# An attention and routed feed-forward layer: new order at both ends, own-tile ranks by a masked score row and column sums, variances on ScalarE

## The edit

- Ranks within the own tile: TensorE adds a large negative mask to the turned score row, so that VectorE's one comparison covers the tie order as well, and the column sums take the own tile in; the second VectorE operation goes. A second transpose puts the row before unmasked beside it, and ScalarE copies both (256 wide).
- The variance of the first layernorm is made by two ScalarE activations behind the squares in place of one VectorE operation.
- Beginning: of VectorE's preparations, only what the biases need stays ahead of the loop, the rest goes into step 2; in steps 1 to 3 VectorE takes 10, 8 and 6 heads of the product (6 before).
- End: other steps and another order for the last three sequences, other PSUM banks for the last two turns, and the last gate behind the turn.

```diff
--- before
+++ after
...
         if b == B - 3:
             usual["rows"] = {r + 10: [0], r + 11: [1, 2], r + 12: [3]}
-            usual["norm"], usual["put"] = {r + 14: rows}, {r + 15: rows}
+            usual["norm"] = usual["put"] = {r + 13: rows[0:3], r + 14: rows[3:4]}
...
-            usual["load"], usual["apply"], usual["turn"] = r + 3, r + 4, r + 5
-            usual["hidden"] = {r + 5: hidden[0:3], r + 6: hidden[3:5], r + 7: hidden[5:6], r + 8: hidden[6:8]}
+            usual["load"], usual["apply"], usual["gate"], usual["turn"] = r + 3, r + 3, r + 3, r + 4
+            usual["hidden"] = {r + 4: hidden[0:2], r + 5: hidden[2:3], r + 6: hidden[3:5], r + 7: hidden[5:6],
+                               r + 8: hidden[6:8]}
...
-            usual["scatter"], usual["load"], usual["apply"], usual["turn"] = {r + 1: tiles}, r + 1, r + 3, r + 5
-            usual["hidden"], usual["rows"] = {r + 5: hidden}, slots(rows, r + 6, 1)
+            usual["scatter"], usual["load"], usual["apply"], usual["turn"] = {r + 1: tiles}, r + 1, r + 2, r + 3
+            usual["hidden"], usual["gate"], usual["rows"] = {r + 5: hidden}, r + 5, slots(rows, r + 6, 1)
...
         if i < 4:
-            return H - 6
+            return (H, H - 10, H - 8, H - 6)[i]
         moves = len(due("scatter", i)) + len(due("put", i))
         return H - max(0, min(moves, 4) - 1) - len(due_batch("route", i))
...
+        def psT(b, a):
+            return {B - 2: [psQ, psF0], B - 1: [psQ, psKV]}.get(b, psF)[a]
...
                     pe.wait_ge(score_ready, T + 1)
-                    wait(pe, q_copied, min(i, NT - 1) + 1)
+                    pe.wait_ge(lat_copied, min(i, NT - 1) + 1)
+                    pe.wait_ge(kv_copied, min(i, NT))
                     wait(pe, row_copied, T)
-                    pe.matmul(psQ[:, 384:512], row_sb[:, T % YR, SCORE:SCORE + 1].broadcast_to([P, P]), ident[:],
-                              start=True, stop=True, is_transpose=True).then_inc(row_made, 1)
+                    if T % TB:
+                        pe.matmul(psKV[:, 384:512], row_sb[:, (T - 1) % YR, SCORE:SCORE + 1].broadcast_to([P, P]),
+                                  ident[:], start=True, stop=True, is_transpose=True)
+                    pe.matmul(psKV[:, 256:384], row_sb[:, T % YR, SCORE:SCORE + 1].broadcast_to([P, P]), ident[:],
+                              start=True, stop=False, is_transpose=True)
+                    pe.matmul(psKV[:, 256:384], ident_b[:], hide_b[:], start=False, stop=True).then_inc(row_made, 1)
...
+                    if b == B - 1:
+                        pe.wait_ge(row_copied, NT)
+                    else:
+                        wait(pe, plus_ready, b * KS - (1 if b == B - 2 else 0))
                     for s in range(KS):
...
                 T = tile(i, 0)
                 if T is not None:
                     project(T)
-                turn(i)
+                units = due("hidden", i)
+                if i < NT:
+                    turn(i)
                 if hidden_early(i):
-                    form_hidden(i)
+                    form_hidden(units)
                 form_rows(i)
-                if row_early(i):
-                    turn_score(i)
+                turn_score(i)
                 T = tile(i, 4)
                 if T is not None:
                     attention_out(T)
-                if not row_early(i):
-                    turn_score(i)
                 T = tile(i, 0)
...
-                if T is not None and T % TB:
...
-                    if n == 1:
+                    if n == 0:
                         wait(pe, rank_ready, b)
...
-                    for j in range(n):
-                        mm = pe.matmul(psR[:, j:j + 1], beats[:, T % 2, j * P:(j + 1) * P], ones_col[:],
+                    for j in range(n + 1):
+                        mm = pe.matmul(psR[:, j:j + 1], beats[:, T % 2, (n - j) * P:(n - j + 1) * P], ones_col[:],
                                        start=False, stop=(n == TB - 1), skip_group_check=True)
                     mm.then_inc(summed, 1)
-                if not hidden_early(i):
-                    form_hidden(i)
+                ahead = hidden_ahead(i)
+                if ahead and not hidden_early(i):
+                    if i >= NT:
+                        turn(i)
+                    form_hidden(units[:ahead])
                 T = tile(i, 3)
                 if T is not None:
                     sum_values(T)
+                if i >= NT:
+                    if not ahead:
+                        turn(i)
+                    form_hidden(units[ahead:])
...
                     act.wait_ge(row_made, T + 1)
-                    if T % TB == 0:
-                        wait(act, compared, T)
+                    wait(act, compared, T)
                     n = T % TB
-                    nc.scalar.activation(score_row[:, n * P:(n + 1) * P], psQ[:, 384:512], ACT.Copy
-                                         ).then_inc(row_copied, 1)
+                    width = 2 * P if n else P
+                    nc.scalar.activation(score_row[:, S - (n + 1) * P:S - (n + 1) * P + width],
+                                         psKV[:, 256:256 + width], ACT.Copy).then_inc(row_copied, 1)
...
                     nc.scalar.activation(square_junk[:], row_sb[:, T % YR, 0:D], ACT.Square,
                                          accum_out=squares1[:, T % 2:T % 2 + 1]).then_inc(squared1, 1)
+                    act.wait_ge(squared1, T + 1)
+                    wait(act, rstd_ready, T - 1)
+                    squares = squares1[:, T % 2:T % 2 + 1]
+                    nc.scalar.activation(var1[:, T % 2, 0:1], squares, ACT.Identity, scale=0.25 / D,
+                                         bias=var_offset[:, 0:1])
+                    nc.scalar.activation(var1[:, T % 2, 1:2], squares, ACT.Identity, scale=(1.0 + EPS / 4) / D,
+                                         bias=var_offset[:, 1:2]).then_inc(stats1_ready, 1)
...
+            for i in range(LASTS):
                 T = tile(i, 2)
-                if T is not None:
-                    exponents(T, H - HALF if tile(i, 4) is not None else 0, H)
+                halfway = HALF if T is not None and i >= 4 else 0
+                copy_sums(i)
+                if i < NT:
+                    copy_projections(i)
+                    copy_chosen(i)
+                    dense_rows(i)
+                    chosen_rows(i)
+                    copy_row(i)
+                    if hidden_early(i):
+                        activate_hidden(i)
+                    if halfway:
+                        exponents(T, 0, halfway)
+                    copy_residual(i)
+                    copy_values(i)
+                    square_rows(i)
+                    if T is not None:
+                        exponents(T, halfway, H)
+                else:
+                    copy_row(i)
+                    copy_residual(i)
+                    square_rows(i)
+                    if T is not None:
+                        copy_chosen(i)
+                        exponents(T, 0, H)
+                    dense_rows(i)
+                    chosen_rows(i)
+                    if T is None:
+                        copy_chosen(i)
...
+                for b in due_batch("gate", i):
                     wait(act, gate_summed, b)
                     nc.scalar.activation(gate_exp[:], chosen_x[:, b % 2, :, SCORE], ACT.Exp, scale=-1.0
@@ -615,7 +695,9 @@
...
-                    pool.tensor_tensor(rank_f[:], rank_part[:], ties[:, b % 2, :], ALU.add).then_inc(rank_added, 1)
+                    if b == 0:
+                        pool.wait_ge(index_step, TB + 3)
+                    pool.tensor_tensor(rank_f[:], rank_part[:], after_own[:], ALU.add).then_inc(rank_added, 1)
...
+            def form_gate(b):
+                dve.wait_ge(gate_exped, b + 1)
+                dve.tensor_scalar(gate_sum, gate_exp[:], 1.0, None, ALU.add).then_inc(gate_summed, 1)
+                dve.wait_ge(gate_summed, b + 1)
+                wait(dve, plus_ready, KS * b)
+                dve.reciprocal(gate[:], gate_sum).then_inc(gate_ready, 1)
+            def prepare_rest():
                 for a in range(KD):
-                    dve.tensor_tensor_reduce(out=router_junk[:], in0=wout_sb[:, a, 0:D], in1=router_sb[:],
...
+                dve.tensor_scalar(after_own[:], own_number.broadcast_to([P, TB]), -1.0, float(P - 1), ALU.mult, ALU.add
+                                  ).then_inc(index_step, 1)
...
+            dve.wait_ge(bias_loaded, 16)
+            later = bias_sb[:, BW:NB].rearrange("p (s e) -> p s e", e=E)[:, :, 0:D]
+            dve.tensor_reduce(bias_mean[:], later, AX.X, ALU.add).then_inc(bias_step, 1)
...
-            dve.wait_ge(bias_loaded, 16)
-            prepare()
+            dve.tensor_scalar(router_half, router_sb[:], router_mean[:], None, ALU.subtract).then_inc(router_step, 1)
+            dve.wait_ge(router_step, 4)
+            dve.wait_ge(bias_step, 3)
...
```

(120 more changed lines are left out.)

74 lines of the change are left out of this document (26 added, 48 removed).

## The computation

```python
# x: (8, 1024, 256); 16 heads of 16; latent width 64; feed-forward width 1024
q  = x @ Wq + bq
k, v = split((x @ Wdown + bdown) @ Wup + bup)            # per head
# q and k of one token are turned by the same angles (rope), which leaves q.k as it was
att = softmax(einsum('bthd,btgd->bthg', q, k) / sqrt(16))   # within one token: head against head
x = layernorm(x + einsum('bthg,btgd->bthd', att, v).reshape(B, T, D) @ Wout + bout)
scores = x @ w_router                                    # one number for each token
top, idx = top_k(scores, 512)                            # half of each sequence of 1024; ties by index
h = gelu(x[idx] @ W1 + b1)
x[idx] += sigmoid(top) * (h @ W2 + b2)
x = layernorm(x)
```

## The kernel as it stood

| | before |
|---|---|
| median time (3 runs, 875.07 to 875.25) | 875.14 us |
| the profiled execution's own time | 874.41 us |
| its span in the trace | 872.6 us |
| granted TensorE clock, mean of full speed | 0.961 |
| PE busy (TensorE matmul) | 750.6 us, 86% |
| DVE busy (VectorE) | 762.2 us, 87% |
| ACT busy (ScalarE) | 621.9 us, 71% |
| POOL busy (GpSimd) | 697.0 us, 80% |

### Its profile

How to read it: one execution, slowest core, us unless ns; L and a number is a source line. 1 busy time by engine, 2 the same in 40 slices (tenths; PEclk the granted TensorE clock), 3 DMA queues, 4 the chain that set the end, 5 groups by cost and what they waited for, 6 DMA issues and landing times. The chain is left out here.

```text
span 872.6 us, 14801 instructions
## 1 busy us (share of the span) xinstructions
PE 750.6 (86%) x4363; PEld 585.4 (67%) x4363; DVE 762.2 (87%) x863; ACT 621.9 (71%) x2908; POOL 697.0 (80%) x359
## 2 busy tenths in 40 slices
PE   7477877676999999998999899989999899989793
PEld 4266766575767776777667776777677766775653
DVE  7999999999999999999999999999999999992100
ACT  2478877667787788868987688868887788675331
POOL 4368888888878899889988899989988998933612
PEclk9799889979999999999999999999999999989997
DMA  2300000101000111101111101110101101011100
GB/s 66 119 13 25 25 26 24 37 21 55 25 24 33 56 37 31 44 26 56 38 37 37 56 26 40 35 62 31 37 31 34 59 31 35 22 37 39 65 13 24
DMA packets 30328, 33.43 MB, mean 38 GB/s; under 512 B 4850, under 2 KB 27488, under 8 KB 30248
## 3 DMA queue, kind: packets, MB, share of 16 engines
q1 hardware_dynamic: 24874, 23.22, 8.4%
q0 software_dynamic: 4608, 8.48, 2.8%
q10 hardware_dynamic: 766, 0.79, 0.3%
HBM read 15.61 MB, written 21.10 MB: 42 GB/s over the span
## 5 line engine op out<-in xcount | busy, mean ns | idle before, releaser
L660 POOL TENSOR_TENSOR qk_prod<-q_sb,kv_sb 128x4096 f32<-128x4096 f32 (+3 forms) x64 | 510.8, 7982 | 23.9 <-ACT kv_sb L542 15.3
L393 PE MATMUL psO<-ident,pv_prod 128*128 128x128 f32 x2048 | 264.6, 288 | 74.6 <-DVE pv_prod L774 74.3
L476 ACT ACTIVATE expo<-logits,neg_max 128x16 f32<-128x16 f32 x1024 | 299.4, 297 | 38.1 <-DVE neg_max L757 37.8
L393 PEld LDWEIGHTS psO<-ident,pv_prod 128*128 128x128 f32 x2048 | 242.4, 149 | 102.6 <-issue 83.2
L774 DVE TENSOR_TENSOR pv_prod<-psD,kv_sb 128x2048 f32<-128x2048 f32 x128 | 287.2, 2285 | 2.2
L754 DVE TENSOR_REDUCE logits<-qk_prod 128x256 f32<-128x4096 f32 x64 | 282.5, 4414 | 6.8 <-issue 6.2
L476 ACT ACTIVATION_READ_ACCUMULATOR expo<-logits,neg_max 128x1 f32 x1024 | 195.2, 191 | 0.0
L370 PE MATMUL psF<-chosenT,w_sb 128*128 128x512 f32 x256 | 117.6, 604 | 2.9 <-ACT chosenT L503 2.9
L383 PE MATMUL psF<-w_sb,hidT 128*128 128x256 f32 x512 | 115.4, 379 | 0.0
L383 PEld LDWEIGHTS psF<-w_sb,hidT 128*128 128x128 f32 x512 | 94.8, 190 | 14.9
L611 POOL TENSOR_TENSOR row_sb<-var,minus_half 128x2 f32<-128x2 f32 x64 | 46.0, 719 | 70.1 <-DVE var L827 69.7
(11 more groups left out here) (110 smaller groups left out, 858.4 us busy)
## 6 DMA issues: line engine op xcount, KB each, us to landing
xT_sb<-xT SPq DMA_DIRECT2D x64, 128.0 KB, 2.1
out<-out_sb SPq DMA_DIRECT2D x64, 128.0 KB, 2.0
chosen_x<-chosen_dram SPq DMA_DIRECT2D x32, 130.0 KB, 2.5
w_sb<-W SPq DMA_DIRECT2D x2, 1024.0 KB, 6.3
chosen_dram<-row_sb,route POOLq DMA_INDIRECT x64, 2.3
out<-plus_sb,target POOLq DMA_INDIRECT x32, 2.5
wq_sb<-Wq ACTq DMA_DIRECT2D x1, 257.0 KB, 3.2
wout_sb<-Wout ACTq DMA_DIRECT2D x1, 256.0 KB, 4.7
```

The source lines that it names most:

```text
L393: mm = pe.matmul(psO[:, a * P:(a + 1) * P], pv_prod[:, g * D + a * P:g * D + (a + 1) * P], ident[:], start=(g == 0 and a == 0), stop=(g == ...
L476: e = nc.scalar.activation(expo[:, u, h * H:(h + 1) * H], logits[:, u, h * H:(h + 1) * H], ACT.Exp, bias=neg_max[:, u, h:h + 1], accum_out ...
L660: pool.tensor_tensor(products(T, 0, hp), heads(q_sb[:, T % QR, 0:hp * DH], 0, hp), keys(T, 0, hp), ALU.mult).then_inc(qk_pool, 1)
```

## Timing with the edit

Change in run time: +0.27%.

| | before | after |
|---|---|---|
| median time | 875.06 us | 877.15 us |
| ratio after to before, 95% interval | | 1.0027 (1.0015 to 1.0038) |
| the profiled execution's span | 872.6 us | 874.4 us |
| VectorE busy (DVE) | 762.2 us | 729.7 us |
| ScalarE busy (ACT) | 621.9 us | 654.9 us |

The account below looks back on a forecast made before the run. The prediction took VectorE to set the pace through the middle. Gains of 30 us (middle), 6 (beginning) and 5 (end) made 41 us, so 834 us; with 3 us for friction 837 us, between 825 and 854.

Parts of the forecast that it names:

- VectorE sets the pace through the middle, so work taken from it is time: Middle of the kernel: VectorE, nine tenths or more busy in nearly every slice, sets the pace; relieving it gains 30 us.
- the forecast's 30 us: Middle: 24 us from 33 us of VectorE work removed, plus some 6 us of its wait for ScalarE's squares.
- some 6 us were to go: Middle: of VectorE's 10.4 us wait for ScalarE's squares, some 6 us gained, other late inputs taking a part.
- ScalarE and TensorE still have gaps.: Middle: ScalarE's two small added activations and TensorE's two small added matmuls a tile meet engines that still have gaps.
- The rival: Every tile: TensorE's value sums end last, VectorE waits, time stays at some 878 us; chance of a slower kernel 0.04.
- The beginning: Start of kernel: fewer preparations ahead and ten VectorE heads bring the first reduction near 17 us, gaining 6 us.
- The end: End of kernel: earlier rank adds, gate's table load out of the way, variance and row off VectorE's queue; 5 us gained.

## Looking back

### Why the prediction was wrong

The forecast was 837 us; measured were 877.15 us, against 875.06 before (ratio 1.0027).

**The main cause.** What VectorE was relieved of did not become time, because in five of the eight steps of each sequence, those around the hidden layer of the sequence before, VectorE does not set the pace alone. There a ring does: VectorE's reduction, ScalarE's exponentials, residual, squares and variance, GpSimd's power, score and next product, and again the reduction, with TensorE's score row feeding ScalarE in the middle. The change lengthened that ring in two places: 0.5 us of variance on ScalarE (from the start of the squares to the next exponential 0.39 us before, 0.91 after), and the score row, which goes ahead of the output projection and through the bank that the value projection needs. The five steps went from 59.4 to 63.9 us a sequence and ate what the rest had won: the beginning 9.0 us, the steps without feed-forward 6.0 us, the end 1.4 us. The row's way is the larger part: with its wait and its place in the order undone the kernel took 864.5 us, 12.7 less, and putting the variance back on VectorE as well gained nothing more (864.4).

**The step that failed: "VectorE sets the pace through the middle, so work taken from it is time".** It was read from the page's slices, where VectorE stood at nine tenths or more nearly everywhere. In these five steps it stood so inside a ring. Where ScalarE had slack it held, though smaller than the forecast's 30 us over some 60 tiles, 0.5 us each: the first 15 steps without feed-forward fell by 0.39 us each, and so did the three light steps of each sequence (36.3 to 35.1 us). Of VectorE's waits some 6 us were to go; they rose from 17.7 to 52.0 us. The term of 30 us for the whole middle came out as -6.0 us in the first stretch and +18.1 us in the rest (17.2 + 0.9). Nor was it only the price of row and variance: with both undone, and only VectorE's own-tile operation (20.3 us) still gone, the middle (3rd to 64th reduction) took 724.1 us, 723.1 before, and VectorE waited 23.3 us for ScalarE's squares in place of 10.4.

**"ScalarE and TensorE still have gaps."** They had, but in the wrong steps and as an average: ScalarE was busy 71% of the span before. In one step behind the last score of a sequence it was busy 9.11 of 10.66 us before, and 13.19 of 13.89 us after. That its time counts there is shown: with the gelu replaced by a plain copy, which takes four table loads of 1.28 us a sequence from ScalarE and nothing from any other engine, the changed kernel took 857.4 us, 19.8 us less (its output is then not the layer's). With the variance alone moved to ScalarE, in the kernel before, the five steps grew by 1.2 us and the kernel took 872.5 us, 3 us less than before for 23 us of VectorE's work and wait.

**The row's way was not looked at.** With the rows turned into the bank of the value sums instead, so that the value projection no longer waits, the changed kernel took 866.9 us; with the old order besides, 864.5 us. With the variance alone put back on VectorE it took 870.9 us; with rows and variance both undone 864.4 us, the five steps at 60.2 us. Undone alone, each gives back 2.4 us of the 4.5 us that a sequence lost, together 3.7 us: two causes that overlap in part. What holds the last 0.8 us, and with it the rest of the middle's gain, stays open.

**The rival** named TensorE as what would end last, at 878 us, inside a chance of 0.04 for a slower kernel. That its time was right to a microsecond is chance, for the mechanism was at best half right: the added work of TensorE and ScalarE did eat the gain, but by the row's place in the order and by ScalarE's chain and in two steps of eight, not by late value sums in every tile; TensorE's idle time ahead of those sums fell from 74.6 to 53.0 us, and of the 52.0 us that VectorE waited, 28.3 were for ScalarE's exponentials and none, by name, for TensorE.

**The beginning** was right in direction and too small: 6 us foreseen, 9.0 us measured. The first reduction came 12 us earlier (27.57 to 15.54; near 17 was foreseen), and 3 us of that were gone again by the third, behind the moved preparations and the products of the next two steps. The forecast counted the number of preparations. By the trace, most of the 12 us came from two long ones, which took 6.19 and 5.03 us while GpSimd's first two products ran, and 0.95 and 0.42 us clear of those products after: 9.9 us together. Why they were long no run shows, and the second reads another operand now.

**The end** was too large: 5 us foreseen, 1.4 us measured. GpSimd's wait ahead of the ranks did go (2.45 to 0.25 us), but the row those ranks need was copied behind a gelu, so the rank add came only 0.6 us earlier after the last reduction (36.6 to 36.0 us). The last hidden units started 1.6 us earlier (58.4 to 56.8 us after it); that they then stood still for 1.47 us, behind ScalarE's norms of the sequence before, left the rows of the last sequence 1.4 us early.

### What to carry to other kernels

Before counting work taken from the busiest engine as time, cut the trace into steps and look at each kind: in a balanced pipeline the busiest engine (here VectorE, 658.5 of 684.0 us between 60 and 744 us, 96%) may be paced by a ring that includes the engine to which the work is about to go. The price of moved work is read where the receiver is full, not from its mean; and a result that goes through another engine's buffer brings a wait into that buffer's next use, so the order of two instructions and the bank they use belong into the sum. Parts that cost are worth undoing one by one and together: here each helped alone (864.5 us with the row's way undone, 870.9 with the variance's), but both together no more than the row's alone (864.4).

### What the runs showed of the hardware

Two activations on 128x1 values took 0.295 and 0.278 us, as long as one on 128x16 (0.295 us mean): on ScalarE a tiny operation costs like a small one. The Trainium skill, page "ScalarE: Activation LUTs", section "What ACT_TABLE_LOAD costs", gives about 280 ns plus 0.83 ns an element for an activation with a pointer bias; by these rows the trace agrees.

The VectorE operation that they replaced was busy 0.213 us, but beside the wait for the squares (10.4 us in 60 tiles) it cost VectorE little time: between its start and that of the next reduction lay 0.13 us (528.88 and 529.01). So 0.13 us of work on one engine became 0.5 us on another. The Trainium skill, page "Perfetto Trace Analysis", section "Optimizing Scalar/DVE Operations", says that offloading to ScalarE may make sense when VectorE is saturated. In the light steps the trace agrees (35.7 us in place of 36.3 with the variance alone moved), in the five steps around the hidden layer it does not (60.6 in place of 59.4); the whole kernel gained 3 us by that move alone.
